# Layer 0 of a GRU graph network: aggregating from the normalised rows instead of from the state transposed back

### What does this kernel compute?

```python
def _L1_gnn_ref(x, adj, weight, w_ih, w_hh, b_ih, b_hh):   # x: (128 graphs, 64 nodes, 128)
    A = (adj != 0).astype(x.dtype)
    h = x
    for i in range(3):
        m = jnp.einsum('bnd,de->bne', h, weight[i])
        aggr = jnp.einsum('bst,bsd->btd', A, m)
        h = _gru_cell(aggr, h, w_ih, w_hh, b_ih, b_hh)
    return h
def _gru_cell(inp, h, w_ih, w_hh, b_ih, b_hh):
    i_r, i_z, i_n = jnp.split(inp @ w_ih.T + b_ih, 3, axis=-1)
    h_r, h_z, h_n = jnp.split(h @ w_hh.T + b_hh, 3, axis=-1)
    r = jax.nn.sigmoid(i_r + h_r)
    z = jax.nn.sigmoid(i_z + h_z)
    n = jnp.tanh(i_n + r * h_n)
    return (1.0 - z) * n + z * h
...
x = x + _L1_gnn_ref(_layernorm(x, axis=-1), adj, L1_gnn_weight, L1_gnn_w_ih, L1_gnn_w_hh, L1_gnn_b_ih, L1_gnn_b_hh)
```

### What was edited?

In layer 0 the aggregation reads the normalised rows `xn` as its tokens; the transposes back and the ScalarE copy to `tok` remain in layers 1 and 2. `xn` becomes two buffers. The aggregation of layer 0 is queued ahead of the wait for the state and of the `w_hh` matmul. The token semaphore counts 4 runs a pair instead of 6 (`tok_of`), and one row transfer of GpSimd that was tied to the token copy is tied to gate r of the run before.

```diff
-        xn = sb("xn", [P, G, D])
+        xn = [sb(f"xn{b}", [P, G, D]) for b in two]
...
+        def tok_of(u):
+
+            n, k = divmod(u, 6)
+            return n * 4 + (k - 2)
...
-            def rows_of(group, m, tick=None, u=None):
+            def rows_of(group, m, tick=None, u=None, back=0):
...
-                    after(pool, tick, u)
+                    after(pool, tick, tok_of(u) if tick is s_tok else u, back)
...
-                    rows_of(even, 4, s_tok, u)
+                    rows_of(even, 4, s_r, u, 1)
...
+                after_step(pe, VR, "cand", u, 2)
+                if l == 0:
+                    wait(pe, AN, "normed", at.s)
+                    wait(pe, VE, "edges", at.s)
+                else:
+                    after_step(pe, VR, "state", u, 2)
+                    for t in range(G):
+                        last = pe.transpose(ps_n[b][:, t * P:(t + 1) * P], h[:, t * P:(t + 1) * P], c.ident[:])
+                    last.then_inc(s_turned, 1)
+                    pe.matmul(ps_hn[b][:], c.w_hh[:, 2 * D:3 * D], h[:], start=True, stop=True)
+                    after(pe, s_tok, tok_of(u))
+                tokens = tok[b] if l else xn[b]
+                for t in range(G):
+                    last = pe.matmul(ps_n[b][:, t * P:(t + 1) * P], tokens[:, t, :], edges[b][:, t, :],
+                                     start=True, stop=True)
+                last.then_inc(s_agged, 1)
                 if l == 0:
                     wait(pe, AH, "state", at.s)
-                else:
-                    after_step(pe, VR, "state", u, 2)
-                after_step(pe, VR, "cand", u, 2)
-                for t in range(G):
-                    last = pe.transpose(ps_n[b][:, t * P:(t + 1) * P], h[:, t * P:(t + 1) * P], c.ident[:])
-                last.then_inc(s_turned, 1)
-                pe.matmul(ps_hn[b][:], c.w_hh[:, 2 * D:3 * D], h[:], start=True, stop=True)
-                after(pe, s_tok, u)
-                if l == 0:
-                    wait(pe, VE, "edges", at.s)
-                for t in range(G):
-                    last = pe.matmul(ps_n[b][:, t * P:(t + 1) * P], tok[b][:, t, :], edges[b][:, t, :],
-                                     start=True, stop=True)
-                last.then_inc(s_agged, 1)
+                    pe.matmul(ps_hn[b][:], c.w_hh[:, 2 * D:3 * D], h[:], start=True, stop=True)
...
-                after(act, s_turned, u)
+                after(act, s_turned, tok_of(u))
...
             def norm_head(at):
-                wait(act, QH, "turned", at.back(1))
-                normalise(act, c, head_norm, GH, AN, xn, at)
+                wait(act, QH, "turned", at.back(2))
+                if at.s >= 2:
+                    after(act, s_agged, u_of(at.s // 2 - 1, 0, at.b))
+                normalise(act, c, head_norm, GH, AN, xn[at.b], at)
...
-                    if has_run:
+                    if has_run and l:
                         tok_out(n, l, b)
```

More of the change, by code:

```diff
@@ L1253, in head @@
                 for t in range(G):
-                    last = pe.transpose(ps_m[:, t * P:(t + 1) * P], xn[:, t, :], c.ident[:])
+                    last = pe.transpose(ps_m[:, t * P:(t + 1) * P], xn[at.b][:, t, :], c.ident[:])
                 last.then_inc(QH.sem, 1)
```

### Where does the old version spend its time?

How to read it: one execution, slowest core, us unless ns; L and a number is a source line. 1 busy time by engine, 2 the same in 40 slices (tenths; PEclk the granted TensorE clock), 3 DMA queues, 4 the chain that set the end, 5 groups by cost and what they waited for, 6 DMA issues and landing times. The chain is left out here.

```text
span 1138.2 us, 27212 instructions
## 1 busy us (share of the span) xinstructions
PE 984.0 (86%) x6880; PEld 807.3 (71%) x6881; DVE 768.5 (68%) x2985; ACT 586.7 (52%) x1485; POOL 599.1 (53%) x622
## 2 busy tenths in 40 slices
PE   4677775699999999759999999999995799999970
PEld 3666665599999999735555555555553799999970
DVE  3666766476666666437788888888875655555548
ACT  3777775334343434235556665666553344444445
POOL 2277777475555555500135554545445677766670
PEclk8777877699999999969999999999996899999995
DMA  9511111242222222130230321303011543333339
GB/s 229 198 48 46 49 47 59 72 112 75 70 70 70 72 70 66 51 110 1 73 89 24 96 67 53 103 21 128 24 36 36 127 112 110 93 94 87 92 133 370
DMA packets 109670, 99.10 MB, mean 87 GB/s; under 512 B 33424, under 2 KB 94480, under 8 KB 109328
## 3 DMA queue, kind: packets, MB, share of 16 engines
q1 hardware_dynamic: 92432, 62.83, 20.1%
q0 software_dynamic: 17152, 35.29, 9.3%
HBM read 55.44 MB, written 42.62 MB: 86 GB/s over the span
## 5 line engine op out<-in xcount | busy, mean ns | idle before, releaser
L1670 POOL DMA_INDIRECT result<-e_y,e_ids x280 | 279.0, 997 | 163.8 <-issue 79.1
L415 POOL DMA_INDIRECT queue<-rows,slots x256 | 262.9, 1027 | 173.2 <-issue 120.7
L1701 PE MATMUL e_ps_h<-e_xT,e_up_of 128*128 128x128 f32 x2240 | 276.4, 277 | 2.2 <-DVE e_hT L1814 1.8
L1701 PEld LDWEIGHTS e_ps_h<-e_xT,e_up_of 128*128 128x128 f32 x2240 | 264.1, 194 | 3.4 <-issue 2.6
L1716 PE MATMUL e_ps_y<-w_sb,e_hT 128*128 x1664 | 208.4, 275 | 0.0
L1716 PEld LDWEIGHTS e_ps_y<-w_sb,e_hT 128*128 128x128 f32 x1664 | 196.9, 192 | 0.2 <-issue 0.2
L1740 ACT ACTIVATE e_hT<-e_ps_h,b_sb 128x128 f32<-128x128 f32 x272 | 77.9, 369 | 112.8 <-PE e_ps_h L1701 111.1
L1771 DVE COPY e_up_of<-w_sb 128x512 f32 x280 | 112.1, 441 | 4.7 <-issue 0.6
L1799 DVE TENSOR_SCALAR e_hT<-e_ps_h,b_sb 128x128 f32<-128x128 f32 x272 | 76.4, 343 | 32.9 <-PE e_ps_h L1701 32.2
L1814 DVE TENSOR_TENSOR e_hT<-e_ps_h,e_gate 128x512 f32<-128x512 f32 x72 | 49.6, 689 | 69.6 <-ACT e_gate L1749 69.5
L1749 ACT ACTIVATE e_gate<-e_ps_h 128x512 f32<-128x512 f32 x72 | 43.0, 597 | 95.5 <-PE e_ps_h L1701 94.2
(11 more groups left out here) (213 smaller groups left out, 1785.4 us busy)
## 6 DMA issues: line engine op xcount, KB each, us to landing
xq<-queue SPq DMA_DIRECT2D x280, 64.5 KB
g_y<-result SPq DMA_DIRECT2D x20, 512.0 KB, 4.0
result<-e_y,e_ids POOLq DMA_INDIRECT x280, 2.4
x_res<-x SPq DMA_DIRECT2D x16, 256.0 KB, 3.7
w_sb<-w SPq DMA_DIRECT2D x2, 2048.0 KB, 11.9
queue<-rows,slots POOLq DMA_INDIRECT x256, 2.3
w_sb<-w SPq DMA_DIRECT2D x16, 256.0 KB
rows<-result SPq DMA_DIRECT2D x8, 512.0 KB, 8.1
```

The source lines that it names most:

```text
L415: pool.indirect_dma_start(out=queue, out_offset=bass.IndirectOffsetOnAxis(ap=c.slots[q][:, k, t:t + 1], axis=0), in_=c.rows[q][:, k, t, :] ...
L1670: pool.indirect_dma_start(out=result, out_offset=bass.IndirectOffsetOnAxis(ap=ids[at_down.k][:, t, :].bitcast(U32), axis=0), in_=y[at_down ...
L1701: last = pe.matmul(ps_h[b][:, t, q * P:(q + 1) * P], up_of[at_up.k % 4][:, t, q * P:(q + 1) * P], xT[at_up.k % 4][:, t, :], start=True, st ...
```

### How fast was the old version?

| | before |
|---|---|
| time, median of 3 runs | 1140.67 us (1140.01 to 1142.61) |
| span of the profiled execution | 1138.2 us |
| TensorE busy, whole span | 984.0 us (86%) |
| VectorE busy | 768.5 us (68%) |
| ScalarE busy | 586.7 us (52%) |
| GpSimd busy | 599.1 us (53%) |
| TensorE busy in 560 to 840 us (GRU stage), sum of seven windows of 40 us | 277.55 of 280 us |
| VectorE busy in the same stretch | 240.3 of 280 us |
| granted TensorE clock in the same stretch | 1.00 |
| granted TensorE clock in 490 to 520 us (start of the stage) | 0.76 |

### What happened to the run time?

The edit hardly moved the run time (-0.46%).

| | before | after |
|---|---|---|
| time, median of 6 runs each | 1140.14 us (1137.9 to 1142.61) | 1135.12 us (1134.32 to 1136.1) |
| ratio, 95% interval | | 0.9954 [0.9944, 0.9965] |
| span of the profiled execution | 1138.2 us | 1132.6 us |
| TensorE busy in 560 to 840 us, of 280 | 277.57 us | 274.40 us |
| ScalarE busy in the same stretch | 173.02 us | 167.36 us |

The ratio means 5.2 us (4.0 to 6.4). The two profiled executions differ by 5.6 us. The last gate matmul of the stage starts at 862.01 us before and at 856.39 us after, 5.62 us earlier, and its first matmul starts at 493.67 and 493.62 us. So between these two executions nothing is won or lost outside the stage.

What follows compares the result with a forecast made beforehand. The prediction took TensorE to set the pace in the GRU stage. Seven pairs (3.2 us), pair 0 (0.9) and the start (2.2) summed to 6.3 us saved, giving 1134.4 us, range 1131.5 to 1138.0.

Steps and rivals of the forecast that it cites:

- Its path and its wait: GRU stage: TensorE sets the pace; at layer 1's token copy, behind the tail's chain, it already waits 0.43 us.
- its three terms: GRU stage gains: 3.2 us from seven pairs, 0.9 us from pair 0, 2.2 us from the start.
- The step that the second group's saving is lost in seven pairs: Layer 1's token copy: TensorE comes 0.44 us earlier, so its wait grows from 0.43 to about 0.9 us.
- The step that the first groups' transposes come off in full: Layer 0 of each pair's first group: 0.47 us of transposes comes off the end; seven pairs at 0.45 give 3.2 us.
- Pair 0: The pair without a tail: it gives twice the 0.45 us of other pairs, 0.9 us.
- The start: Stage start: aggregation moves into TensorE's 3.63 us idle time and transposes go; about 2.5 us, taken as 2.2 us.
- a clock that rises no sooner: Stage start at the lower clock: what it leaves slow lowers the gain from about 2.5 us to 2.2 us.
- The way to a slower kernel: Earlier matmuls and moved GpSimd row transfers stretch the tail's chain 1 us in seven pairs: about 1142 us; slower, chance 0.05.

### Why was the prediction right?

It forecast 1134.4 us (1131.5 to 1138.0) and 1135.12 was measured; it summed to 6.3 us, and the profiled GRU stage shows 5.5 us up to its last pair. Its path and its wait were right; of its three terms two were too high, by 1.1 us together, and one was too low by 0.3 us.

Of the 16 groups two, a first and a second one, alternate as a pair; pairs are counted from 0. The tail is the last work on the pair before, which runs inside the next pair, so pair 0 has none. A step is the distance between the last gate matmuls of two successive groups, and the start is the time from the stage's first matmul to that of pair 0's first group in layer 0.

**Main cause.** In the GRU stage TensorE is nearly always busy (277.57 of the 280 us from 560 to 840 us before), and leaving out the transposes takes 0.48 us of its time (a step of 7.40 us became 6.92) off layer 0 of each first group of a pair. In the second group of a pair it takes 0.53 us off as well (7.01 to 6.48), and this is given back at once, since the next step grows from 8.05 to 8.58 us. The parts of the gain up to the last pair: 1.27 us in the start, 0.68 in pair 0's second group, 0.66 in pair 1's first, 0.48 in each of six later ones (2.88), 5.49 us in all; the first groups of the seven later pairs are 3.54 of them. With the change made for the first groups alone the stage was 4.82 us shorter, with the whole change 5.47.

**The step that the second group's saving is lost in seven pairs** held. TensorE's wait for layer 1's token copy, behind the tail's statistics, GpSimd's rstd and the tail's normalise on ScalarE, grew from 2.7 to 6.4 us over the stage, by 0.53 us a pair; the forecast had 0.43 growing to about 0.9 us in one pair, and 0.95 was read there. With the first groups' tail normalise freed from statistics and rstd the wait was zero, and the change was worth 7.64 us of the stage instead of 5.47. The part that still went missing then, 0.27 us in most pairs, went to a wait for the second group's tail. With the change made for the first groups alone, the wait was 0.42 us again.

**The step that the first groups' transposes come off in full** held: 0.47 us was taken from the rows, 0.48 was measured. With four unused transposes run in their place the step was 7.31 us, though the ScalarE copy stayed out, so 0.39 of the 0.48 us is TensorE's time for the transposes; what is left is 0.09 us for the copy, the second buffer and all else. With the rise of the clock brought forward in both, the changed kernel's stage was 3.22 us longer with transposes in every group's layer 0 than with them at the start alone. Pair 1 gave 0.66 us, so seven pairs gave 3.54 us where the forecast had 3.2.

**Pair 0 was counted too high**: 0.9 us, twice a group's transposes, beside the start. The first group's transposes were in the start's term already, so the forecast counted them twice. Its second group gave 0.68 us: the transposes (0.44), and the wait for the token copy and a slightly shorter aggregation.

**The start was the mis-sized term**: 2.2 us forecast, 1.27 measured. The mechanism was right: the aggregation ran while TensorE would have waited for the state, and the transposes were gone, 0.91 + 1.70 = 2.61 us of the stretch. But the forecast allowed only 0.3 us for a clock that rises no sooner. It rose at 504.2 to 504.3 us in both kernels, so the two gate matmuls that read the state slid into the half-speed part and took 3.32 instead of 2.08 us, 1.24 us of the 2.61. Most of the other 0.1 us went ahead of them: the first matmul that reads the state took 1.87 us from start to start (498.30 to 500.17), where it took 1.71 (499.32 to 501.03), against 0.06 us by which the state came earlier. At full clock the same work would be worth about as much: with extra transposes that brought the rise forward, 16 of them before and 4 after, the starts were 10.96 and 9.52 us, 1.44 apart.

**The way to a slower kernel**, a tail chain stretched by 1 us in each pair, didn't come: the steps into layer 0 of the second group and into layer 1 of the first took 15.06 us together in both kernels, so the chain kept its length while its start and its end both moved with the first group's saving.

### What carries over to other kernels?

On an engine that looks busy all the time, look for the small waits that are left (here 0.43 us once a pair): work taken off just ahead of one only widens it, while the same work taken off elsewhere comes off the end. To see what a saving is worth, put it against the chain that ends at the next wait, from the point where that chain starts; in this kernel only what was saved before that point counted (0.48 us a pair), and what was saved behind it (0.53) did not. The wait's own row understates it: a wait listed with 0.43 us cost 0.60 us (with it gone the step fell from 8.05 to 7.45), as the matmul ahead of it is listed with 1.02 us but lets the next one start after 0.86 us.

Where a stage starts at the lower clock, work that moves forward doesn't bring the rise with it by itself, and part of the time that it saves at that clock goes back to what follows (here 1.24 of 2.61 us). Useful work moved into the idle time, or even work whose result nobody reads, can be worth more by bringing the rise forward than by itself: compare the time from the first matmul to the rise.

### What did the runs show of the hardware?

More work made the kernel faster. Sixteen transposes whose result nobody reads, put into the kernel before in 3.6 us of idle time, cut the stretch from the first matmul to the first group's last gate matmul from 13.71 to 10.96 us (medians of the whole kernel in that round: 1142.4 and 1136.84 us). Four of them in the changed kernel cut it from 12.44 to 9.52 us. Without them TensorE had 1.1 us of transposes and, in the changed kernel, 2.0 us of aggregation in flight, each followed by a wait, then work without a gap from 498.3 to 498.4 us on, and the clock stayed at 0.50 (1.2 GHz) until 10.6 us after the first matmul. With them TensorE worked through (in the kernel before), or with one wait of 0.56 us (in the changed one), and the clock was full 3.8 to 3.9 us after the first matmul. These are profiled executions, one of each kernel; whether every execution rises at the same place isn't shown.

The Trainium skill, "TensorE: Matmul & The Clock Gate", Part 1, says that the clock is set by how busy the engine has recently been, and these runs agree: a rise 10.6 us after the first matmul became one at 3.8 to 3.9 us. Part 4 of the same page says that the full clock doesn't engage for the engine's transpose mode, which doesn't count as busy in the same way. In the kernel before with the extra transposes nothing but transposes (float32) had run from 494.35 us to the rise at 498.2 us; the measurement decides, and here the clock rose while they ran. The rows list them as MATMUL with the identity as an operand.

One float32 matmul of 128 x 512 in the program, listed as x2, took 0.86 us from start to start at the full clock (504.81 to 505.67 before) and 1.71 us at the lower one (501.02 to 502.73 after), twice as long, so here the lower clock cost the whole factor.
